# Issuing the input loads of a convolution pipeline from GpSimd's queue

### Which function is being tuned?

```python
# x: (8, 32, 384, 384) f32
def _L0_conv_ref(x, w_off, b_off, w_dcn, b_dcn):
    off = (sigmoid(conv2d(x, w_off, b_off, 1, 1)) - 0.5) * 2.0     # 3x3, 32 -> 64 channels
    offx, offy = off of each plane
    # every point of a plane is sampled at most one pixel away, bilinearly
    sampled = v00*(1-wy)*(1-wx) + v01*(1-wy)*wx + v10*wy*(1-wx) + v11*wy*wx
    return conv2d(sampled, w_dcn, b_dcn, 1, 1)                      # 3x3, 32 -> 32 channels

def _gn(v, G=16, eps=1e-5):      # group norm, two channels a group, over each image
    return (v - mean) / sqrt(var + eps)

x = x + _L0_conv_ref(_gn(x), w_off, b_off, w_dcn, b_dcn)
```

### What does the change do?

The load issues move from SyncE's step to a step loop of GpSimd's, with the same two holds ahead of them. GpSimd's inverse root, so far alone in a loop over images, stands in that step loop behind the loads of the last step but one of each image.

```diff
--- before.py
+++ after.py
@@ -168,7 +168,7 @@
         out_mm = sem("out_mm")
         out_done = sem("out_done")
 
-        held = {"sp": sem("sp_held"), "dve": sem("dve_held")}
+        held = {"sp": sem("sp_held"), "dve": sem("dve_held"), "pool": sem("pool_held")}
 
         def hold(eng, name, semaphore, value):
 
@@ -220,24 +220,6 @@
 
         @block.sync
         def _(sp):
-            def load(b, row0, slot, first, last):
-
-
-                landed = rows_in[slot % AHEAD]
-                for r in range(QR):
-                    dst = x_in[r * C:(r + 1) * C, slot]
-                    if first and r == 0:
-                        sp.dma_start(dst[:, 1], image_rows(b, QR - 1, 3)).then_inc(landed, 16)
-                        sp.dma_start(dst[:, 0, 1:3], image_rows(b, 0, 2)).then_inc(top_in, 16)
-                        sp.dma_start(dst[:, 0, 0:1], image_rows(b, 1, 1)).then_inc(top_in, 16)
-                    elif last and r == QR - 1:
-                        sp.dma_start(dst[:, 0], image_rows(b, H - QR - 2, 3)).then_inc(landed, 16)
-                        sp.dma_start(dst[:, 1, 0:2], image_rows(b, H - 2, 2)).then_inc(bottom_in, 16)
-                        sp.dma_start(dst[:, 1, 2:3], image_rows(b, H - 2, 1)).then_inc(bottom_in, 16)
-                    else:
-                        sp.dma_start(dst.rearrange("c g k w -> c g (k w)"), windows(b, row0 + r)).then_inc(landed, 16)
-
-
             for q in range(CHUNKS):
                 if q >= NF:
                     sp.wait_ge(stat_seq, q - NF + 1)
@@ -255,19 +237,9 @@
             sp.dma_start(a_src[:, :], avg_src).then_inc(consts_in, 16)
             sp.dma_start(a_dst[:, :], avg_dst).then_inc(consts_in, 16)
 
-            for s in range(AHEAD):
-                load(0, s * SR, s, s == 0, False)
-
             def step(b, i, u, s, fresh):
                 m = i * U + u
                 n = b * STEPS + m
-                nxt = (b + 1) % B
-
-                hold(sp, "sp", out_done, n + AHEAD - NX + 1 + CREDIT)
-                hold(sp, "sp", norm_done, n + 1)
-                over = s is not None and s >= STEPS - AHEAD
-                bb, row = (nxt, (s + AHEAD - STEPS) * SR) if over else (b, (m + AHEAD) * SR)
-                load(bb, row, (u + AHEAD) % NX, over and row == 0, s == STEPS - 1 - AHEAD)
                 if not (fresh and s < LAG):
                     before = s is not None and s < LAG
                     store(n - LAG, b - 1 if before else b, (STEPS + s - LAG if before else m - LAG) * SR, u - LAG)
@@ -310,8 +282,6 @@
 
             for k in range(2):
                 sp.wait_ge(stored[k], (B * STEPS // 2 + 1) * STORED)
-            for k in range(AHEAD):
-                sp.wait_ge(rows_in[k], (B * STEPS // AHEAD + 1) * ROWS_IN)
 
 
         @block.gpsimd
@@ -335,9 +305,45 @@
                 pool.wait_ge(var_ready, images)
                 nc.gpsimd.tensor_tensor(coef_next[:, 0:1], gvar[:, :], minus_half[:, :], ALU.pow).then_inc(root_done, 1)
 
+            def load(b, row0, slot, first, last):
+
+
+                landed = rows_in[slot % AHEAD]
+                for r in range(QR):
+                    dst = x_in[r * C:(r + 1) * C, slot]
+                    if first and r == 0:
+                        pool.dma_start(dst[:, 1], image_rows(b, QR - 1, 3)).then_inc(landed, 16)
+                        pool.dma_start(dst[:, 0, 1:3], image_rows(b, 0, 2)).then_inc(top_in, 16)
+                        pool.dma_start(dst[:, 0, 0:1], image_rows(b, 1, 1)).then_inc(top_in, 16)
+                    elif last and r == QR - 1:
+                        pool.dma_start(dst[:, 0], image_rows(b, H - QR - 2, 3)).then_inc(landed, 16)
+                        pool.dma_start(dst[:, 1, 0:2], image_rows(b, H - 2, 2)).then_inc(bottom_in, 16)
+                        pool.dma_start(dst[:, 1, 2:3], image_rows(b, H - 2, 1)).then_inc(bottom_in, 16)
+                    else:
+                        pool.dma_start(dst.rearrange("c g k w -> c g (k w)"), windows(b, row0 + r)).then_inc(landed, 16)
+
+
             root(1)
-            with pool.Fori(0, B) as b:
-                root(b + 2)
+
+            for s in range(AHEAD):
+                load(0, s * SR, s, s == 0, False)
+
+            def step(b, i, u, s, fresh):
+                m = i * U + u
+                n = b * STEPS + m
+                nxt = (b + 1) % B
+
+                hold(pool, "pool", out_done, n + AHEAD - NX + 1 + CREDIT)
+                hold(pool, "pool", norm_done, n + 1)
+                over = s is not None and s >= STEPS - AHEAD
+                bb, row = (nxt, (s + AHEAD - STEPS) * SR) if over else (b, (m + AHEAD) * SR)
+                load(bb, row, (u + AHEAD) % NX, over and row == 0, s == STEPS - 1 - AHEAD)
+                if s == STEPS - 2:
+                    root(b + 2)
+
+            images(pool, step)
+            for k in range(AHEAD):
+                pool.wait_ge(rows_in[k], (B * STEPS // AHEAD + 1) * ROWS_IN)
 
 
         @block.scalar
```

### What does the profiler show before the change?

One profiled execution on the slowest core, in us unless ns is written; L12 is line 12 of the kernel. 1 busy time (PEld: TensorE's weight loads), 2 busy tenths in 40 slices (PEclk: granted clock), 3 DMA queues, 4 the chain that ended last, 5 costly groups with the idle time before them and its releaser, 6 DMA issues.

```text
span 5438.8 us, 90454 instructions
## 1 busy us (share of the span) xinstructions
PE 4761.6 (88%) x27684; PEld 2098.4 (39%) x27684; DVE 5107.4 (94%) x4008; ACT 4511.4 (83%) x4981; POOL 65.9 (1%) x22
## 2 busy tenths in 40 slices
PE   4888988888888889888898888988898898888987
PEld 2444443333433334333343333433343333333333
DVE  8999999999999999999999999999999999999898
ACT  7888878888788887899778887788977888778886
POOL 1000000000000000000000000000000000000000
PEclk9999999899998999999999999999999999999999
DMA  7888878777787777888777787788867788687786
GB/s 232 213 212 211 205 186 211 198 198 192 186 204 198 197 193 183 204 213 213 190 191 195 200 208 184 189 212 200 217 180 196 199 207 203 172 202 198 197 210 177
DMA packets 456728, 1084.20 MB, mean 199 GB/s; under 512 B 93984, under 2 KB 242240, under 8 KB 456512
## 3 DMA queue, kind: packets, MB, share of 16 engines
q1 hardware_dynamic: 415040, 930.66, 69.5%
q10 hardware_dynamic: 41472, 151.01, 9.1%
HBM read 626.75 MB, written 150.99 MB: 143 GB/s over the span
## 4 chain that ended last, share of the span: by engine, by line
PE 28%; issue 23%; ACT 15%; DVE 13%; DMA 12%; SPq 8%; DVEq 0%; ACTq 0%
PE p_out L478 15%; PE p_off L478 13%; DMA samp_dn<-samp 12%; ACT norm L356 6%; DVE near L639 4%; ACT pick L428 4%; DVE samp L615 3%; ACT shift L430 3%; SPq L286 2%; SPq L285 2%; SPq L284 2%; SPq L279 2%; SPq L278 1%; DVE near L597 1%; DVE near L627 1%
## 5 line engine op out<-in xcount | busy, mean ns | idle before, releaser
L478 PE MATMUL p_off<-norm,wt 128*64 128x384 f32 x18432 | 3060.0, 488 | 35.0 <-issue 27.6
L478 PE MATMUL p_out<-samp_up,wt 128*64 128x384 f32 x4608 | 1775.0, 540 | 574.9 <-DMA samp_dn<-samp 532.0
L478 PEld LDWEIGHTS p_off<-norm,wt 128*64 128x64 f32 x18432 | 1365.3, 137 | 1659.8 <-issue 1599.8
L478 PE MATMUL p_out<-samp_dn,wt 128*64 128x384 f32 x4608 | 1776.9, 541 | 0.0
L478 PEld LDWEIGHTS p_out<-samp_up,wt 128*64 128x64 f32 x4608 | 670.0, 151 | 1599.6 <-issue 1522.0
L627 DVE COPY_PREDICATED near<-pick,norm 128x2313 f32<-128x2313 uint32 x384 | 1067.0, 2779 | 229.9 <-ACT pick L428 228.8
L372 ACT ACTIVATE near<-norm 128x2313 f32<-128x2313 f32 x385 | 819.0, 2127 | 380.6 <-DVE samp L615 380.1
L428 ACT ACTIVATE pick<-p_off,bias 128x764 f32<-128x764 f32 (+1 forms) x768 | 685.4, 892 | 426.6 <-PE p_off L478 426.0
L356 ACT ACTIVATE norm<-x_in,coef 128x2304 f32<-128x2304 f32 x385 | 888.5, 2308 | 1.9 <-ACT coef L379 1.9
L430 ACT ACTIVATE shift<-p_off,bias 128x768 f32<-128x768 f32 x768 | 686.6, 894 | 0.0
L653 DVE TENSOR_TENSOR near<-shift,near 128x1544 f32<-128x1544 f32 x384 | 677.7, 1765 | 0.1
(11 more groups left out here) (46 smaller groups left out, 995.4 us busy)
## 6 DMA issues: line engine op xcount, KB each, us to landing
x_in<-in_x SPq DMA_DIRECT2D x1531, 288.0 KB, 5.4
out<-res SPq DMA_DIRECT2D x1536, 96.0 KB, 5.1
stat_in<-in_x ACTq DMA_DIRECT2D x288, 512.0 KB, 5.0
samp_up<-samp SPq DMA_DIRECT2D x384, 289.5 KB, 4.0
samp_dn<-samp SPq DMA_DIRECT2D x384, 289.5 KB, 4.7
samp_up<-samp SPq DMA_DIRECT2D x768, 48.2 KB, 4.6
samp_dn<-samp SPq DMA_DIRECT2D x768, 48.2 KB, 4.8
x_in<-in_x SPq DMA_DIRECT2D x36, 512.0 KB, 5.2
```

The lines of the kernel that those rows point to most:

```text
L478: mm = nc.tensor.matmul(dst[half * HALF:(half + 1) * HALF, g, 0:W], wt[:, v, conv_no, dx, :], src[:, g, dx:dx + W], start=(dx == 0), stop= ...
```

### What were the times without the change?

| what | value |
|---|---|
| median of 3 runs | 5404.24 us |
| span of the profiled execution | 5438.8 us |
| VectorE busy | 5107.4 us, 94% |
| TensorE busy | 4761.6 us, 88% |
| ScalarE busy | 4511.4 us, 83% |
| GpSimd busy | 65.9 us, 1% |
| queue q1 (SyncE's loads, stores, moves) | 930.66 MB, 69.5% of 16 engines |
| chain of waits: TensorE, issue, ScalarE, VectorE, DMA, SyncE's queue | 28, 23, 15, 13, 12, 8% |
| last small move (L288), issue to landing | 4.7 us median |
| loads of x (L238), issue to landing | 5.4 us median |
| inverse root on GpSimd (L336), 9 times | 0.55 / 4.74 / 10.77 us (min, median, max) |

### What was predicted before the run?

VectorE, busy 94% of the span, was taken as the bound, stopped mostly by a late `pick` and behind it TensorE awaiting the last move. 5404 + 37 (root) + 26 (moves) = 5467 us; forecast 5465, 8 in 10 between 5370 and 5620.

### What happened to the run time?

Slower: a run takes 3.1% more time than it did.

| | before | after |
|---|---|---|
| median | 5401.52 us (5384.39 to 5426.7, 4 runs) | 5595.06 us (5569.65 to 5618.52, 4 runs) |
| span of the profiled execution | 5438.8 us | 5567.8 us |
| VectorE idle (span less busy time) | 331.4 us | 449.0 us |
| TensorE idle just before `p_out` | 574.9 us | 703.2 us |

The ratio after to before is 1.0312, with a 95% interval of 1.0262 to 1.0363: the change makes the kernel slower. Its median is 193.5 us higher; the two medians divide to 1.0358, near the upper end of the interval. The granted TensorE clock is 0.952 of full speed in both profiled executions. The profiled pair is closer together than the medians: before, the profiled span is longer than any of the four timed runs; after, it is that of the fastest of its four, and the three others show a granted clock of 0.941 to 0.946.

A forecast was written before the change was run, and what follows sets the result against it.

The forecast's parts named there:

- freeing SyncE is worth nothing in itself: SyncE's queue: taking four load issues off it, 1.9 us a step, frees time nobody waits for; no gain counted.
- the inverse root behind the loads holds VectorE 7 us an image, 57 us in all and 37 after slack: GpSimd's program: the root starts after the result and four load issues, holding VectorE eight times; 37 us added after slack.
- loads beside the moves delay 129 moves by 0.2 us, 26 us in all: DMA engines: loads leaving sooner from another queue land moves 0.2 us later in 129 steps VectorE feels; 26 us added.
- The rival: SyncE's queue without loads: moves land 0.6 us sooner, returning 77 us over 129 waits, about 5365 us; chance of faster 0.14.

The follow-up runs named there:

- both held: The changed kernel with GpSimd's loads and SyncE's stores both held until the step's moves have landed; 5524.8 us, ratio to the kernel before 1.0223.

### Why was the prediction wrong in its size?

The forecast was slower, 5465 us, in a range of 5370 to 5620 us; measured were 5595.06 us. The direction held and the range held the time; the growth was 193.5 us where 61 us had been forecast.

**Main cause.** In each step six small DMAs, the moves, carry the samples to other partitions, and the output convolution needs the last of them. With the change the loads start about 1 us sooner (a median of 3.5 us after the first move, before 4.4), so that a mean of 65 of their packets, before 37, begin while the last move is under way. The last move's data ends 0.8 us later, and its landing is signalled a mean of 5.05 us after the issue, not 4.24. TensorE's output convolution waits for that landing: its idle time rose from 574.9 to 703.2 us. It reaches VectorE in two ways: the result's operation waits 54.4 us more for the output convolution itself, and the operations behind the next offset convolution wait 37.0 us more for `pick`. With a single hold that keeps GpSimd's loads back until the last move is issued, the landing takes 3.85 us and the kernel 5242.86 us (ratio to before 0.9683), where the change alone took 5595.06 us (1.0312).

**That freeing SyncE is worth nothing in itself:** borne out. SyncE's wait for the samples grew from 1849.3 to 2906.1 us, and the time did not fall. But the step overlooked that taking the loads away also moves the stores, from 6.8 to 4.3 us after the first move. That is worth time once the loads are held back: with loads starting 4.7 us after the first move in both, the kernel with the stores ahead of them ran 5242.86 us and the one with the stores behind 5402.92 us (ratios 0.9683 and 0.995). In the change itself little of it shows: holding its stores until the moves had landed cost it only 35 us more (5595.06 to 5630.32 us, not run together).

**That the inverse root behind the loads holds VectorE 7 us an image, 57 us in all and 37 after slack:** the mechanism is there, the size was off. VectorE waits 17.4 us for it in all, 0.7 before. The forecast took the median of 4.7 us that a root took before; with GpSimd issuing loads just ahead of it, it took under 0.6 us in every image. The four issues ahead of it, put at 1 us each by an estimate that no row gave, took 2.35 us together.

**That loads beside the moves delay 129 moves by 0.2 us, 26 us in all:** this is the step that failed, by its size. The mean delay of the landing was 0.8 us in the place of 0.2, and the forecast took 0.2 us without a row that gives it. The 129 steps were too few as well: they are those in which VectorE waited for a late `pick` before the change. With it there are 167, and TensorE waits for the last move 260 times, before 229. The forecast also left out the shorter way, from the output convolution straight to the result's operation, which grew more than the one by `pick` (54.4 us against 37.0). In the place of 26 us, TensorE's idle time ahead of the output convolution grew by 128.3 us (89.1 of it put down to the last move's landing) in a profiled execution whose span grew by 129.0 us. The medians grew by 193.5 us; what made the further 64 us is not shown.

**The rival, that without the loads in SyncE's queue the moves land 0.6 us sooner and the time is 5365 us:** not in the change, where the moves landed later. Once the loads were also held until the last move was issued, the moves landed 0.4 us sooner than before the change and the time was 3.2% below that before (ratio 0.9683, 0.961 to 0.9757). It takes that hold, which the rival did not have.

**That GpSimd's queue is not in itself the cause** was shown apart. With loads from GpSimd at nearly the old start, and the stores behind them as of old, the kernel took 5402.92 us, 0.995 of the kernel before on the same chip (0.9915 to 0.9984). The Trainium skill says in DMA: Bandwidth & Descriptors, section Issuing engines are not separate DMA queues, that DMAs started by different engines run and interleave on the same 16 DMA engines, and that issuing from several saves the sequencers' issue time alone. This case agrees: packets of both queues ran at once, the issue time that SyncE saved bought nothing, and moving the loads with their start changed by only 0.2 us moved the time by half a per cent. What those 0.2 us are worth was not parted from the queue's own share.

**The order of stores and loads** is explained only in part. In the two kernels whose loads start 4.7 us after the first move, the moves' last packet ends at nearly the same time with stores first or loads first (3.16 and 3.21 us after the last issue). But with stores first 8.0 load packets begin before it ends and the signal of the landing follows it by 0.69 us; with loads first it is 24.5 packets and 0.89 us. In the kernel before and in the changed one the signal follows by 0.96 us. The same page of the Trainium skill, section Queues, rings and completion order, says that the semaphore's increment is a strongly ordered write that lands only after every earlier write of that DMA engine, across its queues. A load's packet caught ahead of it could lengthen the lag in this way; no run here shows that write by itself. Whether 0.2 us in the signal accounts for all of the 160 us, or whether other traffic has a part, stays open.

### What carries over to other kernels?

Before moving a DMA issue to an idle engine, look at what the old program order held back: here the loads stood behind six moves by nothing but the order of SyncE's list, and the new queue needed one explicit wait to keep them there. Of several DMAs issued in one stretch, the one that an engine waits for goes first, and bulk traffic with steps of slack goes behind it; put a price on each 0.1 us of its landing by the idle time that the waiting engine shows, and look at the spread of the landings, as their median can stay where it is. A hold can be too late as well: loads held until the moves had landed ran into the next step's moves, and the kernel took 5365 us (ratio 0.9911), where a hold of about 1.2 us had given 5243 (0.9683).

### What did the runs show of the hardware?

- GpSimd's tensor operation on 128x1 took a median of 4.74 us (up to 10.77) after hundreds of idle microseconds, and 0.56 to 0.57 us in every image once GpSimd issued DMAs all along.
- One load's issue took a median of 527 ns on GpSimd (the changed kernel) and 326 ns on SyncE (the kernel before).
- The matmuls of `p_out` averaged 543 ns with 703.2 us of idle time ahead of them (the change, granted clock 0.952) and 512 ns with 500.9 us (loads held until the last move is issued, 0.976), and TensorE's busy time fell by 115.5 us. That the shorter waits raised the clock is not shown: with 574.9 us of idle time (before) it was 0.952 too, and with 694.5 us (both held) 0.966.
- The signal of a landing followed the moves' last packet by 0.66 us where hardly a load packet began after the last move's issue (0.5 in the mean), and by 0.9 to 1.0 us where 25 to 67 did.
